# Depthwise taps as 32x32 tiles, one layer-norm chain, and second-norm statistics joined to the pointwise convolutions

## The diff under test

All nine taps of all pairs are computed on TensorE first. Each 128x128 diagonal is used as four 32x32 blocks, each for four chunks of pixels, which makes 16 tiles for each tap and four chunks; their results lie so that a bank holds one quarter of the channels, and one chunk in each quarter of the partitions. One layer-norm chain then serves all images. The first pointwise convolution reads that layout with 32x64 tiles and writes the usual one. The last convolution for the statistics is moved from `head` into the same pipeline, as plain float32 with 64x128 tiles, one image and two bands each; `head` gets the statistics ready made.

```diff
 def stem(...):
-            sp.dma_start(pw1[:, :], w_pw1).then_inc(mid_in, 16)
+            for j in range(4):
+                for s in range(2):
+                    sp.dma_start(pw1q[j * 32:(j + 1) * 32, s, :], w_pw1[s * 32:(s + 1) * 32, 0:C]).then_inc(mid_in, 16)
+                    sp.dma_start(parq[j * 32:(j + 1) * 32, s, :],
+                                 params[s * 32:(s + 1) * 32, 0:P_PW1B]).then_inc(mid_in, 16)
...
 def middle(...):        # QUAD = 4, QUADS = 2, DUOS = 16, UNITS = 4, SUB = 32
         @block.gpsimd
-            for u in range(PAIRS * CHUNKS):
...
-                for n in range(SIDE_DW):
...
-                    nc.gpsimd.tensor_tensor(o, o, side[:, u % 2, n, :], ALU.add)\
-                        .then_inc(side_step if n < SIDE_DW - 1 else side_added, 1)
...
         @block.vector
-            for t in range(PE_DW):
+            for t in range(DW):
                 last = nc.vector.tensor_scalar(diag[:, t, :], matrix(M_ID), pcol(P_DW + t), None, ALU.mult)
...
-                for t in range(PE_DW + SIDE_DW, DW):
-                    link(nc.vector.scalar_tensor_tensor(out=o, in0=window(p, t, GROUP * ROWS2, k * ROWS2),
-                                                        scalar=pcol(P_DW + t), in1=o, op0=ALU.mult, op1=ALU.add))
...
+            for p in range(PAIRS):
+                for q in range(QUADS):
+                    for i in range(QUAD):
+                        dve.wait_ge(o_ready, (p * QUADS + q) * QUAD + i + 1)
+                        last = nc.vector.bn_stats(o_stats[:, 2 * p + i // 2, 2 * q + i % 2, :], chunk(p, q * QUAD + i))
...
+            for d in range(1, DUOS + 2):
+                if d - 1 < DUOS:
+                    for n in range(2):
...
+                        dve.wait_ge(pw2_done, u + 1)
                         nc.vector.scalar_tensor_tensor(
...
+                if d >= 2:
+                    for v in range((d - 2) * UNITS, (d - 1) * UNITS):
+                        for r in range(2):
+                            dve.wait_ge(band_done, v + 1)
+                            nc.vector.bn_stats(b_stats[:, v % 2, v // 2 * 2 + r, :], bank[4 + v % 2 * 2 + r][:, :])\
+                                .then_inc(band_seen, 1)
...
         @block.tensor
-                for t in range(PE_DW):
-                    last = nc.tensor.matmul(bank[u % 3][:, :], diag[:, t, :], window(p, t, ROWS2, k * ROWS2),
-                                            start=(t == 0), stop=(t == PE_DW - 1))
+            def taps(p, q):
+                pe.wait_ge(h_ready, [q + 1, 3, 4, 5][p])
+                v = p * QUADS + q
+                if v >= 2:
+                    pe.wait_ge(o_ready, QUAD * (v - 1))
+                for t in range(DW):
+                    for i in range(QUAD):
+                        lo, hi = i * SUB, (i + 1) * SUB
+                        for j in range(QUAD):
+                            last = nc.tensor.matmul(bank[v % 2 * QUAD + i][j * SUB:(j + 1) * SUB, :],
+                                                    diag[lo:hi, t, lo:hi],
+                                                    window(p, t, ROWS2, (q * QUAD + j) * ROWS2, lo, hi),
+                                                    start=(t == 0), stop=(t == DW - 1))
...
+            def first(d):
...
+                for s in range(2):
+                    for jj in range(2):
+                        lo = (side * 2 + jj) * SUB
+                        for b in range(2):
+                            last = nc.tensor.matmul(bank[jj][b * C:(b + 1) * C, :], pw1s[lo:lo + SUB, 2 * p + b, s, :],
+                                                    chunk(p, q * QUAD + 2 * b + s)[lo:lo + SUB, :],
+                                                    start=(s == 0), stop=(s == 1))
...
+            def second(d):
+                pe.wait_ge(mid_ready, d + 1)
+                for n in range(2):
...
+                    nc.tensor.matmul(bank[2 + n][:, :], pw2[:, :], mid[:, d % 2, n, :],
+                                     start=True, stop=True).then_inc(pw2_done, 1)
...
+            def bands(d):
+                for v in range(d * UNITS, (d + 1) * UNITS):
+                    u, e = v // 2, v % 2
+                    if e == 0:
+                        pe.wait_ge(h2_ready, u + 1)
+                    if v >= 2:
+                        pe.wait_ge(band_seen, 2 * (v - 1))
+                    for r in range(2):
+                        lo, hi = r * C, (r + 1) * C
+                        last = nc.tensor.matmul(bank[4 + e * 2 + r][:, :], c2c[lo:hi, 2 * e:2 * e + 2, :],
+                                                chunk(u // CHUNKS, u % CHUNKS)[lo:hi, :], start=True, stop=True)
+                    last.then_inc(band_done, 1)
...
+            for d in range(DUOS + 2):
+                if d < DUOS:
+                    first(d)
+                if 1 <= d <= DUOS:
+                    second(d - 1)
+                if d >= 2:
+                    bands(d - 2)
...
 def head(...):
-            for u in range(PIECES):
...
-                for n in range(BANDS):
...
-                    terms = [(c2_hi, z_hi), (c2_lo, z_hi), (c2_hi, z_lo)]
-                    for t, (weights, part) in enumerate(terms):
-                        last = nc.tensor.matmul(bank[u % 2 * 4 + n][:, :], weights[:, n, :], part[:, u % SPLITS, :],
-                                                start=(t == 0), stop=(t == len(terms) - 1))
...
-                    nc.vector.bn_stats(b_stats[:, n, u, :], bank[u % 2 * 4 + n][:, :]).then_inc(band_seen, 1)
```

More of the change, by code:

```diff
@@ L35 @@
 DW = 9
-PE_DW = 3
-SIDE_DW = 2
 KW = 9
@@ L107, in sweep_block_kernel @@
             stem(nc, sem, x, w_c1, w_pw1, w_pw2, w_c2, params, mats,
-                 z, z_stats, pw1, pw2, c2, par, mat, pcol, matrix, bank)
+                 z, z_stats, pw1q, parq, pw2, c2, par, mat, pcol, matrix, bank)
             taps = whole.enter_context(nc.sbuf_tensor("taps", [P, SWEEPS * SHIFTS, P], F32, side="right"))
-            middle(nc, sem, kern, z, z_stats, pw1, pw2, pcol, matrix, bank, taps)
-            head(nc, sem, x, x1s, z, c2, pcol, matrix, bank, gn2_scale, gn2_bias)
+            b_stats = first.enter_context(nc.sbuf_tensor("b_stats", [P, 2, BANDS // 2 * PAIRS * CHUNKS, BNF], F32,
+                                                         side="right"))
+            middle(nc, sem, kern, z, z_stats, pw1q, parq, pw2, c2, b_stats, pcol, matrix, bank, taps)
+            head(nc, sem, x, x1s, z, c2, b_stats, pcol, matrix, bank, gn2_scale, gn2_bias)
         sweeps(nc, sem, x1s, out, taps, gn2_scale, gn2_bias, bank)
 def stem(nc, sem, x, w_c1, w_pw1, w_pw2, w_c2, params, mats,
-         z, z_stats, pw1, pw2, c2, par, mat, pcol, matrix, bank):
+         z, z_stats, pw1q, parq, pw2, c2, par, mat, pcol, matrix, bank):
     QUART = 4
@@ L285, in _, with middle @@
                                          bias=zbias[:, q:q + 1]).then_inc(z_done, 1)
-def middle(nc, sem, kern, z, z_stats, pw1, pw2, pcol, matrix, bank, sweep_taps):
+def middle(nc, sem, kern, z, z_stats, pw1q, parq, pw2, c2, b_stats, pcol, matrix, bank, sweep_taps):
+    QUAD = 4
+    QUADS = CHUNKS // QUAD
+    DUOS = PAIRS * CHUNKS // 2
+    UNITS = BANDS
+    SUB = 32
+    LO = H2 // 2 + 1
     with ExitStack() as ctx:
@@ L294, in middle @@
         h = sb("h", [P, PAIRS, H2 + 2, PADW])
[L295 to L299, removed]
+        diag = sb("diag", [P, DW, P])
+        c2c = sb("c2c", [P, BANDS, C])
+        o_stats = sb("o_stats", [P, B, 2 * QUADS, BNF])
+        pw1s = sb("pw1s", [P, B, 2, C])
+        mean_w = sb("mean_w", [P, P])
+        mid = sb("mid", [P, 2, 2, CHUNK])
         mv = sb("bn1_mv", [P, 2])
@@ L302, in middle @@
         affine = sb("bn1_affine", [P, 3])
-        lmv = sb("ln_mv", [P, 2])
-        lst = sb("ln_st", [P, 8])
+        lmv = sb("ln_mv", [P, B, 2])
+        ldev = sb("ln_dev", [P, B])
+        lvar = sb("ln_varc", [P, B])
+        lmean = sb("ln_meanc", [P, B])
+        lstd = sb("ln_stdc", [P, B])
+        lscale = sb("ln_scale", [P, B, 2])
+        lshift = sb("ln_shift", [P, B, 2])
+        lbias = sb("ln_biasc", [P, PAIRS])
         epst = sb("mid_eps", [P, 1])
@@ L308, in middle @@
         zero_h = sem("zero_h")
+        c2c_ready = sem("c2c_ready")
+        mean_w_set = sem("mean_w_set")
         diag_ready = sem("diag_ready")
@@ L336, in middle, with window, chunk @@
         h2_ready = sem("h2_ready")
-        GROUP = 2
-        def window(p, t, rows, r0=0):
-            return h[:, p, r0 + t // 3:r0 + t // 3 + rows, t % 3:t % 3 + W2]
+        band_done = sem("band_done")
+        band_seen = sem("band_seen")
+        def window(p, t, rows, r0, lo=0, hi=P):
+            return h[lo:hi, p, r0 + t // 3:r0 + t // 3 + rows, t % 3:t % 3 + W2]
+        def chunk(p, k):
+            return z[:, p, k * CHUNK:(k + 1) * CHUNK]
         block = ctx.enter_context(nc.Block())
@@ L388, in _ @@
```

(208 more changed lines are left out.)

89 lines of the change are left out of this document (18 added, 71 removed).

## The computation

```python
x = x + L0(group_norm(x))          # this block
x = x + L1(group_norm(x))          # four recurrent sweeps, untouched

def L0(x):
    h = concat(haar_dwt(x))                        # 64 x 64 pixels
    h = gelu(batchnorm(conv1x1(h, w_c1, b_c1)))    # 64 channels
    res = h
    o = dwconv3x3(h, dw_w, dw_b)                   # nine taps a channel
    o = layernorm_chw(o, gn_g, gn_b)               # one mean and variance per image
    o = gelu(conv1x1(o, pw1_w, pw1_b))
    o = conv1x1(o, pw2_w, pw2_b)
    h = o + res
    h = gelu(batchnorm(conv1x1(h, w_c2, b_c2)))    # 256 channels, norm over all images
    return haar_idwt(split(h, 4))
```

## Where the time went without the edit

| what | us |
|---|---|
| median of the timed runs | 3179.51 |
| the profiled execution, its own time | 3180.88 |
| the profiled execution, its span in the trace | 3178.8 |
| TensorE busy with matmuls in the span | 2814.0 (89%) |
| VectorE busy | 1826.7 (57%) |
| ScalarE busy | 704.0 (22%) |
| GpSimd busy | 469.8 (15%) |

### One profiled run, no edit

One profiled execution on the slowest core, in us unless ns is written; L12 is line 12 of the kernel. 1 busy time (PEld: TensorE's weight loads), 2 busy tenths in 40 slices (PEclk: granted clock), 3 DMA queues, 4 the chain that ended last, 5 costly groups with the idle time before them and its releaser, 6 DMA issues. The chain is left out here.

```text
span 3178.8 us, 59671 instructions
## 1 busy us (share of the span) xinstructions
PE 2814.0 (89%) x21626; PEld 2537.8 (80%) x21626; DVE 1826.7 (57%) x4965; ACT 704.0 (22%) x1534; POOL 469.8 (15%) x315
## 2 busy tenths in 40 slices
PE   5977696564999999999999996999999999999980
PEld 2433273222999999999999996999999999999980
DVE  6657797886444444466666664444444466666661
ACT  1164324544400355500000002300555400000000
POOL 0065145774000000000000404000000000000410
PEclk9988898876999999999999998999999999999995
DMA  6400004999720000000000336860000000000528
GB/s 264 172 17 0 0 27 130 259 264 253 186 44 0 0 0 0 0 0 0 0 0 0 53 53 185 246 96 1 0 0 0 0 0 0 0 0 0 84 35 198
DMA packets 445719, 204.18 MB, mean 64 GB/s; under 512 B 274929, under 2 KB 439025, under 8 KB 439409
## 3 DMA queue, kind: packets, MB, share of 16 engines
q1 hardware_dynamic: 445680, 203.75, 25.0%
HBM read 136.59 MB, written 67.11 MB: 64 GB/s over the span
## 5 line engine op out<-in xcount | busy, mean ns | idle before, releaser
L1009 PE MATMUL bank<-line,taps 128*128 128x128 f32 x20320 | 2273.9, 274 | 43.5 <-DVE line L1044 41.8
L1009 PEld LDWEIGHTS bank<-line,taps 128*128 128x128 f32 x20320 | 2272.9, 191 | 44.3 <-DVE line L1044 42.2
L1032 DVE SCALAR_TENSOR_TENSOR line<-bank,y 128x128 f32<-128x128 f32 x2032 | 675.6, 332 | 1057.5 <-PE bank L1009 1054.9
L1034 DVE SCALAR_TENSOR_TENSOR y<-bank,y 128x128 f32 (+1 forms) x1520 | 566.5, 373 | 0.0
L989 ACT ACTIVATE y<-fresh 64x128 f32 (+1 forms) x1024 | 326.3, 319 | 652.5 <-DVE fresh L1034 646.5
L893 POOL TENSOR_TENSOR y<-y,res 128x1024 f32<-128x1024 f32 x50 | 124.5, 2540 | 2216.8 <-DVE y L1034 2112.1
L978 ACT ACTIVATE y<-y,gn_bias,gn_scale x128 | 93.7, 802 | 677.3 <-DMA y<-x_rows 676.2
L670 PE MATMUL bank<-z,c 128*128 128x512 f32 x256 | 154.2, 760 | 92.1 <-DVE x L819 89.1
L670 PEld LDWEIGHTS bank<-z,c 128*128 128x128 f32 x256 | 59.6, 245 | 185.9 <-DVE x L819 114.6
L1034 DVE SCALAR_TENSOR_TENSOR fresh<-bank,y 128x128 f32<-128x128 f32 x512 | 144.0, 281 | 0.0
L267 PE MATMUL bank<-xb,scaled 128*128 128x512 f32 x256 | 122.3, 639 | 0.0
(11 more groups left out here) (131 smaller groups left out, 926.7 us busy)
## 6 DMA issues: line engine op xcount, KB each, us to landing
xb<-in_x SPq DMA_DIRECT2D x16, 2048.0 KB, 17.0
xc<-in_x SPq DMA_DIRECT2D x32, 1024.0 KB, 10.2
x_rows<-x SPq DMA_DIRECT2D x64, 512.0 KB, 7.6
y<-x_rows SPq DMA_DIRECT2D x32, 1024.0 KB, 8.3
res<-x_rows SPq DMA_DIRECT2D x512, 64.0 KB, 2.6
out<-y SPq DMA_DIRECT2D x128, 256.0 KB, 4.8
taps<-in_kern SPq DMA_DIRECT2D x1, 1280.0 KB, 5.4
mat<-in_mats SPq DMA_DIRECT2D x1, 384.0 KB, 8.2
```

Source lines behind the costliest of these rows:

```text
L1009: last = nc.tensor.matmul(sums(c, sweep, parity), taps[:, sweep * SHIFTS + d, :], line[:, c, :, d:d + W2], start=(d == 0), stop=(d == SHIF ...
L1032: nc.vector.scalar_tensor_tensor(out=inner(line, c), in0=sums(c, sweep, parity), scalar=0.0, in1=src, op0=ALU.max, op1=ALU.add).then_inc(l ...
L1034: nc.vector.scalar_tensor_tensor(out=dst, in0=sums(c, sweep, parity), scalar=0.0, in1=src, op0=ALU.max, op1=ALU.add).then_inc(y_ready[c], 1)
```

## On the chip

Change in run time: -2.5%.

The kernel takes 3100.67 us after the change (median of four runs, 3098.25 to 3102.22) against 3179.61 us before it: 79 us less, a ratio of 0.975 with a 95% interval of 0.9733 to 0.9767. The profiled execution took 3098.25 us, its span is 3096.5 us.

The account below looks back on a forecast made before the run. TensorE's tiled taps, then VectorE's pace in the pipeline, were to bound the changed stretch: 10 + 100 + 130 + 10 = 250 us instead of 324, 74 us less, giving 3,107 us, range 3,050 to 3,320 us.

Parts of the forecast that it names:

- likeliest case: Nine taps on TensorE: sixteen 32x32 tiles run side by side, 68 us before allowances; faster by over 0.2% had chance 0.60.
- stretch of 250 us: From the statistics of the stem's output to those of the second norm: 250 us instead of 324, 74 us less.
- The term for the taps, 100 us: Nine taps on TensorE: 72 steps of 0.94 us, 68 us, and half as much again for weight loads and starts.
- The term for the pipeline, 130 us: Pipeline behind the taps: 16 steps, VectorE 7.1 us each, 113 us; 130 us with fill, tile-shape changes and clock dips.
- The small terms: Before the taps 8 us and 2 us for six more diagonals; layer-norm chain and closing statistics add 10 us.
- The rival: Taps: only neighbouring tiles' records overlap, 1,152 matmuls at 0.47 us, 541 us; no own chance, slower by over 0.2% 0.37.
- The price of 3,620 us: Whole kernel: its end near 3,620 us if the 1,152 tile matmuls of the taps cost 0.47 us each, 541 us.
- The fourfold overlap: Taps on TensorE: 1,152 x 0.94 / 4 = 271 us, kernel ending near 3,277 us; no chance of its own given.
- The break-even of 174 us of taps: Nine taps on TensorE: at 174 us of taps the change would neither gain nor lose.

## Looking back

### Why the prediction was right, and where its terms were off

The main cause of the 79 us is that sixteen 32x32 tiles of the float32 taps run side by side: all nine taps took TensorE 75.6 us. The prediction took this as its likeliest case. With the tiles replaced by full 128x128 matmuls and the rest of the change kept, the kernel took 3278.56 us, 178 us more, and slower than the kernel before by 98 us. The other source is smaller: the second-norm statistics, 93 us by themselves before, cost 78.4 us in the common pipeline (3100.67 us against 3022.26 us with them left out), 15 us of gain. The part from the taps to the residual sum gave the other 65 us: 226.9 us before, about 162 us after. How those 65 us divide between the tiles, the relief of VectorE and GpSimd, and one layer-norm chain in place of four was not tried; what is shown is that without the tiles the whole change loses.

**The forecast of 3,107 us** lies 6 us from 3100.67 us, and its stretch of 250 us from the measured 243.5 us, but two of its terms were off, by 24 us too much and 17 us too little, and largely cancelled. So the mechanism was right, and the closeness of the total is in part luck.

**The term for the taps, 100 us,** was 68 us for sixteen tiles wholly side by side and half as much again for starts and loads. Measured: 75.6 us. At full clock a step of 32 records takes 1.01 us, next to 0.86 us for one full matmul; 72 steps are 73 us, and the first 10 us, at a granted clock of 0.76, cost some 3 us more. The term was too large by 24 us. Its 0.94 us for one full matmul was an average over a stretch that began at the low clock, 0.76 on the mean of its first 10 us: weight loads stood 0.85 us apart up to 184.48 us, and then 0.43 us apart, which is 0.86 us a matmul. The Trainium skill, page "TensorE: Matmul & The Clock Gate", section "Part 3: Packing small matmuls — row/col tiling", gives a measured speedup of 10.6 times for sixteen 32x32 tiles over 512 columns; 16 x 0.86 us over 1.01 us is 13.6 times here, in a steady stream of float32 tiles at full clock, and the measurement decides.

**The term for the pipeline, 130 us,** was the step that failed: it let VectorE set the pace with 7.1 us for two chunks. Measured: 8.57 us a step, 147.2 us in all. VectorE worked 6.7 us of a step and waited for the rest; TensorE had 6.9 us of matmuls, the changes of tile shape between three kinds of work, and waits for VectorE between its eight matmuls for the statistics. With half of VectorE's statistics taken away the step fell only to 7.80 us and the kernel by 11 us. Two engines with nearly equal loads, each waiting for the other through two pairs of banks, took longer than either alone. The prediction had counted VectorE's work alone. Sixteen steps of 8.57 us are 137 us where it had 113 us; its allowance of 17 us covered the 10 us of fill and part of the rest, and the term fell short by 17 us.

**The small terms** held nearly: 10 us before the taps was 8.0 us, as the 1.3 us that six more diagonals took on VectorE were won back by a first gelu cut in two (the taps start 2.3 us after it begins instead of 3.9 us), and 10 us for layer norm and closing was 8.9 + 3.6 = 12.5 us.

**The rival, that the two records of one tile hold up all other tiles,** with 541 us of taps, did not come true in this order of the loops: a record starts each 32 ns, so a tile's second record waits while other tiles' records pass. Its mechanism is real in other orders. With all nine taps of a tile in a row the next tile started only four records before the end, and the kernel took 4562.33 us. With two taps of a tile in a row (four records) it took 3177.12 us, no gain worth the name: the taps took 151 us, and their bursts of 36 records point to about nine tiles at once. So the gain hangs on the loop order, tap outside and tile inside, which the prediction did not argue. The price of 3,620 us that the prediction set on this rival was added up wrong: 541 us in place of 100 us, on top of its own 3,107 us, is about 3,548 us. The Trainium skill, page "TensorE: Matmul & The Clock Gate", section "Architectural detail: the array is 16× 32×32, not 1× 128×128", gives TensorE a queue of 64 with a partial window for reordering. With two taps in a row the bursts are 36 records with 36 loads, 72 instructions; whether such a queue sets their size stays open.

**The fourfold overlap** that the prediction priced at 271 us of taps came out, with one row of four tiles at a time, at 387 us and 3415.54 us for the kernel. The granted clock stayed at 0.50 throughout. At full clock it would have been about half of that, an estimate, and so less than the 271 us: it was the clock that the prediction did not count, not the overlap.

**The break-even of 174 us of taps** was set too high, mainly by what the pipeline took beyond its term: with two taps in a row the taps took 151 us, and the kernel already only matched the one before.

### What to carry to other kernels

Diagonal or otherwise blockwise weights on TensorE can be cut into 32x32 tiles with each tile on other data: sixteen float32 tiles over 512 columns cost 1.01 us where one full matmul cost 0.86 us. Put the tiles in the innermost loops and what accumulates in one tile outermost, for the same 1,152 matmuls took 75.6 us that way and 151, 387 and 1,534 us in three other orders. When two stages are merged into one pipeline, sum both engines' work per step and the waits between them, as the busier engine's work alone gave 7.1 us where the step was 8.57 us.

### What the runs showed of the hardware

- The granted clock differed between the orders although TensorE had no idle time in any of them. With sixteen tiles side by side it was 0.76 over the first 10 us and then 1.00, and with full 128x128 matmuls 0.79 and then 1.00; with four tiles side by side it stayed at 0.50 (1.2 GHz) for 387 us, with mostly one tile for 1,534 us; with two taps of a tile in a row it was 0.50 for some 50 us and then 1.00. So the orders that lost overlap paid for it a second time in the clock.
- The runs with two taps in a row fell into two groups, 3161 us (three of ten) and 3176 to 3179 us (seven). Their mean granted clock was 0.949 to 0.950 and 0.943 to 0.945. The one trace, of the slower group, shows the clock rising between 230 and 240 us; that it rose earlier in the faster group fits, but is not shown.
- The traces fit a tile that takes in four float32 records (two matmuls), the running one included, while a fifth stops the start of records for other tiles: 18 records of a tile in a row took 14 steps of 0.854 us before the pattern repeated, with one tile in use and with four in use alike.
